# Group sums of a graph layer: messages as stationary fp32 operand, a one-hot of 64 nodes as moving one

**Profile.** The page is one execution under the profiler, slowest core; times in us unless marked ns, Lnnn a source line. Parts: engine busy times, 40 slices in busy tenths (PEclk is TensorE's granted clock), DMA queues, the critical chain, the costliest instruction groups (busy, mean ns, idle before and its releaser), DMA issues.

```text
span 881.6 us, 15169 instructions
## 1 busy us (share of the span) xinstructions
PE 826.4 (94%) x5349; PEld 686.1 (78%) x5349; DVE 573.4 (65%) x1033; ACT 329.0 (37%) x677; POOL 252.4 (29%) x241
## 2 busy tenths in 40 slices
PE   2999999999999999897899999999968999999994
PEld 1989999888888888786688777777746888788883
DVE  4889999354224244466799999999944521232587
ACT  2521212312113100142698888888833321211110
POOL 2000000000000000134777777777700000244453
PEclk9999999999999999999899999999967999999997
DMA  6201001001001121067988888888710110110244
GB/s 209 48 0 49 1 0 49 1 1 48 1 1 59 38 68 52 28 212 260 290 247 245 244 247 237 247 248 238 229 35 25 49 48 0 48 48 20 65 143 129
DMA packets 56582, 92.71 MB, mean 105 GB/s; under 512 B 6132, under 2 KB 27880, under 8 KB 56526
## 3 DMA queue, kind: packets, MB, share of 16 engines
q0 software_dynamic: 13360, 43.79, 17.0%
q1 hardware_dynamic: 37598, 37.82, 13.7%
q10 hardware_dynamic: 5568, 10.36, 3.3%
HBM read 81.53 MB, written 10.42 MB: 104 GB/s over the span
## 4 chain that ended last, share of the span: by engine, by line
PE 66%; DVE 11%; POOL 11%; issue 8%; DMA 3%; DVEq 1%; ACT 1%; SPq 0%; ACTq 0%; POOLq 0%
PE ps L1228 35%; PE ps L1261 13%; POOL gathered L465 10%; PE ps L1302 5%; PE ps L1301 5%; DVE m_lo L1001 3%; PE ps L1221 3%; DVE gathered L994 3%; DMA gathered<-p_table,srcI 1%; DMA p_table<-va 1%; PE ps L1266 1%; PE ps L1255 1%; DVE Racc L1012 1%; PE ps L1363 1%; PE ps L1362 1%
## 5 line engine op out<-in xcount | busy, mean ns | idle before, releaser
L465 POOL DMA_INDIRECT gathered<-p_table,srcI x166 | 172.8, 1041 | 59.4 <-issue 50.0
L453 POOL TENSOR_TENSOR xt<-x,h 128x512 f32<-128x512 f32 x10 | 13.2, 1324 | 382.7 <-ACT h L621 382.7
L1261 PE MATMUL ps<-hot_dst,hot_src 128*128 128x128 f16 x1830 | 115.1, 221 | 5.1 <-DVE hot_src L885 5.1
L1261 PEld LDWEIGHTS ps<-hot_dst,hot_src 128*128 128x128 f16 x1830 | 104.3, 98 | 10.5 <-DVE hot_src L885 8.9
L994 DVE TENSOR_TENSOR gathered<-ps,gathered 128x1024 f32<-128x1024 f32 x83 | 100.5, 1211 | 2.2 <-DMA gathered<-p_table,srcI 2.2
L1001 DVE SCALAR_TENSOR_TENSOR m_lo<-gathered,m_hi 128x1024 fp32r<-128x1024 f32 x83 | 100.6, 1212 | 0.0
L885 DVE TENSOR_SCALAR hot_src<-iota,srcF 128x1280 f16<-128x1280 f16 x183 | 100.1, 547 | 0.0
L641 ACT ACTIVATE m_hi<-gathered 128x1024 fp32r<-128x1024 f32 x83 | 88.0, 1061 | 30.7 <-DVE gathered L994 30.4
L1302 PE MATMUL ps<-u_lo,AT_r 128*128 128x512 f32 x200 | 77.8, 389 | 0.0
L1301 PE MATMUL ps<-u_hi,AT_r 128*128 128x512 f32 x200 | 77.8, 389 | 0.0
L1349 PE MATMUL ps<-W1b_hi,eaT_hi 128*128 128x512 f32 x166 | 73.1, 440 | 1.1 <-DVE eaT_lo L988 0.8
(11 more groups left out here) (263 smaller groups left out, 1696.2 us busy)
## 6 DMA issues: line engine op xcount, KB each, us to landing
ea<-in_edge_attr SPq DMA_DIRECT2D x83, 128.0 KB, 3.6
stage<-in_L_gnn_W_ih SPq DMA_DIRECT2D x3, 1024.0 KB, 5.2
stage<-in_L_gnn_W_hh SPq DMA_DIRECT2D x3, 1024.0 KB, 5.9
gathered<-p_table,srcI POOLq DMA_INDIRECT x166, 4.1
h_stash<-h ACTq DMA_DIRECT2D x10, 256.0 KB, 4.1
p_table<-va ACTq DMA_DIRECT2D x10, 256.0 KB, 4.1
xh_stash<-xt SPq DMA_DIRECT2D x10, 256.0 KB, 8.9
te<-h_stash SPq DMA_DIRECT2D x10, 256.0 KB, 2.9
```

Source lines behind the costliest of these rows:

```text
L465: pool.indirect_dma_start(out=gathered[b][:, j * D:(j + 1) * D], out_offset=None, in_=p_table[:, :], in_offset=bass.IndirectOffsetOnAxis(a ...
L1261: pe.matmul(A[:, s * P:(s + 1) * P], hot_src[j][:, s * P:(s + 1) * P], hot_dst[j][:, :], start=False, stop=False)
```

**Starting point.**

| what | value |
|---|---|
| time, median of 3 runs | 883.26 us (882.53 to 883.46) |
| profiled execution | 883.44 us, span 881.6 us |
| busy over the span | PE 826.4 us, DVE 573.4 us, ACT 329.0 us, POOL 252.4 us |
| edge stage | about 421 to 662 us |
| m_lo (VectorE, 128x1024) | 83 of 1212 ns |
| addition of gathered rows (VectorE, 128x1024) | 83 of 1211 ns |
| one-hot on ScalarE | 166 of 392 ns (apart) and one of 401 ns a pair (hot) |
| sums: m_hi x one-hot, m_lo x one-hot (TensorE) | 166 records of 410 ns, 166 of 403 ns |

**Task.**

```python
m_in = jnp.concatenate([h[src], edge_attr], axis=1)
m = jax.nn.relu(m_in @ W1.T + b1) @ W2.T + b2
agg = jax.ops.segment_sum(m, dst, num_segments=h.shape[0])
gi = agg @ W_ih.T + b_ih
gh = h @ W_hh.T + b_hh
...
h_new = (1.0 - z) * n + z * h
```

**Change tried.** The messages stay one fp32 tile (m). Each 128x128 block of them is the stationary operand of a true fp32 matmul, and the one-hot of 128 edges x 64 nodes is the moving one, so that four matmuls of 64 columns per tile take the place of two of 512, and the sums come out with features on the partitions: no copy to SBUF and no transposes behind them. VectorE makes the one-hots of a group of six tiles in one instruction, in place of ScalarE's two steps per pair, and adds half as wide a window to Racc twice as often. Two PSUM banks take turns. The sums of pair n-1 are made in step n, before they were those of n-2. There is a sixth buffer for gathered rows. The loop for the left-over tile is changed alike, with 128 nodes.

```diff
-NG = 14
-GT = 12
+GT = 6
+NG = -(-ET // GT)
 GP = GT // 2
+W = 64
 NPAIR = (ET - 1) // 2
 PAIRS_OF = [min(GP, NPAIR - g * GP) for g in range(NG)]
-BASE_MAX = NP - P
+BASE_MAX = NP - W
 NW = 10
-GB = 5
+GB = 6
...
-                act.activation(m_hi[n % MB][:, :], gathered[n % GB][:, :], ACT.Relu).then_inc(S["m_hi"], 1)
-
-            def distances(n):
-                if n:
-                    act.wait_ge(S["hot_made"], n)
-                for j in range(2):
-                    act.activation(apart[:, j * P:(j + 1) * P], iota[:, :], ACT.Abs,
-                                   bias=dstR[:, 2 * n + j:2 * n + j + 1], scale=-1.0).then_inc(S["apart_made"], 1)
-
-            def one_hot(n):
-                act.wait_ge(S["apart_made"], 2 * (n + 1))
-                act.activation(hot[n % MB][:, :], apart[:, :], ACT.Relu, bias=1.0, scale=-1.0)\
-                   .then_inc(S["hot_made"], 1)
-
-            def take_window(g):
-                act.wait_ge(S["summed"], min(GP * (g + 1), NPAIR))
-                if g >= 2:
-                    act.wait_ge(S["R_T"], g - 1)
-                act.activation(Rtmp[g % 2][:, :], bank[4], ACT.Copy).then_inc(S["R_out"], 1)
+                act.activation(m[n % MB][:, :], gathered[n % GB][:, :], ACT.Relu).then_inc(S["m_made"], 1)
...
-            def lo_of_messages(n):
-                dve.wait_ge(S["m_hi"], n + 1)
-                if n >= MB:
-                    dve.wait_ge(S["summed"], n - MB + 1)
-                dve.scalar_tensor_tensor(m_lo[n % MB][:, :], gathered[n % GB][:, :], 0.0, m_hi[n % MB][:, :].bitcast(f32),
-                                         ALU.max, ALU.subtract).then_inc(S["m_lo"], 1)
+            def one_hots(g):
+                if g >= 2:
+                    dve.wait_ge(S["summed"], GP * (g - 1))
+                t = 2 * PAIRS_OF[g]
+                dve.tensor_tensor(hot[g % 2][:, 0:t * W].rearrange("p (t n) -> p t n", t=t),
+                                  iota[:, 0:W].unsqueeze(1).to_broadcast([P, t, W]),
+                                  dstR[:, g * GT:g * GT + t].unsqueeze(2).to_broadcast([P, t, W]),
+                                  ALU.is_equal).then_inc(S["hot_made"], 1)
 
             def add_window(g):
                 base = dve.value_load(tab2[0:1, 2 + g:3 + g], min_val=0, max_val=BASE_MAX)
-                dve.wait_ge(S["R_T"], g + 1)
+                dve.wait_ge(S["summed"], min(GP * (g + 1), NPAIR))
                 if g:
                     dve.wait_ge(S["R_added"], g)
                 else:
                     dve.wait_ge(S["racc_zero"], 1)
-                o = Racc[:, :, bass.ds(base, P)]
-                dve.tensor_tensor(o, bank[5].rearrange("p (k n) -> p k n", k=KC), o, ALU.add).then_inc(S["R_added"], 1)
+                o = Racc[:, :, bass.ds(base, W)]
+                dve.tensor_tensor(o, bank[4 + g % 2][:, 0:KC * W].rearrange("p (k n) -> p k n", k=KC), o, ALU.add)\
+                   .then_inc(S["R_added"], 1)
...
+            one_hots(0)
             for n in range(NPAIR):
                 add_gathered(n)
-                if n:
-                    lo_of_messages(n - 1)
+                if n % GP == 1 and n // GP + 1 < NG:
+                    one_hots(n // GP + 1)
                 if n + 3 < NPAIR:
                     lo_of_edges(n + 3)
-                if n >= GP + 2 and (n - 2) % GP == 0:
-                    add_window((n - 2) // GP - 1)
-            lo_of_messages(NPAIR - 1)
+                if n >= GP and n % GP == GP - 1:
+                    add_window(n // GP - 1)
+            add_window(NG - 2)
...
             def sum_messages(n):
                 g, i = n // GP, n % GP
-                pe.wait_ge(S["m_lo"], n + 1)
-                pe.wait_ge(S["hot_made"], n + 1)
-                if i == 0 and g:
-                    pe.wait_ge(S["R_out"], g)
+                pe.wait_ge(S["m_made"], n + 1)
+                if i == 0:
+                    pe.wait_ge(S["hot_made"], g + 1)
+                    if g >= 2:
+                        pe.wait_ge(S["R_added"], g - 1)
                 for j in range(2):
-                    h = hot[n % MB][:, j * P:(j + 1) * P]
-                    pe.matmul(bank[4], h, m_hi[n % MB][:, j * D:(j + 1) * D], start=i == 0 and j == 0, stop=False)
-                    last = pe.matmul(bank[4], h, m_lo[n % MB][:, j * D:(j + 1) * D],
-                                     start=False, stop=i == PAIRS_OF[g] - 1 and j == 1)
+                    h = hot[g % 2][:, (2 * i + j) * W:(2 * i + j + 1) * W]
+                    for b in range(KC):
+                        last = pe.matmul(bank[4 + g % 2][:, b * W:(b + 1) * W],
+                                         m[n % MB][:, j * D + b * P:j * D + (b + 1) * P], h,
+                                         start=i == 0 and j == 0 and b == 0,
+                                         stop=i == PAIRS_OF[g] - 1 and j == 1 and b == KC - 1)
                 last.then_inc(S["summed"], 1)
-
-            def turn_window(g):
-                pe.wait_ge(S["R_out"], g + 1)
-                if g:
-                    pe.wait_ge(S["R_added"], g)
-                for b in range(KC):
-                    last = pe.transpose(bank[5][:, b * P:(b + 1) * P], Rtmp[g % 2][:, b * P:(b + 1) * P], ident[:, :])
-                last.then_inc(S["R_T"], 1)
...
-                if n >= GP + 2 and (n - 2) % GP == 0:
-                    turn_window((n - 2) // GP - 1)
-                if n >= 2:
-                    sum_messages(n - 2)
+                if n >= 1:
+                    sum_messages(n - 1)
```

More of the change, by code:

```diff
@@ L143, in build_gnn @@
         window = misc("window", [P, NW], f32)
-        tab2 = misc("tab2", [1, 32], i32)
+        tab2 = misc("tab2", [1, 48], i32)
         sums = misc("sums", [P, 3, NT], f32)
@@ L203, in build_gnn @@
         in_m = inside(0, 24)
-        m_hi = [in_m(f"m_hi{j}", [P, 2 * D], f32r) for j in range(MB)]
-        m_lo = [in_m(f"m_lo{j}", [P, 2 * D], f32r) for j in range(MB)]
+        m = [in_m(f"m{j}", [P, 2 * D], f32) for j in range(MB)]
+        gathered = [in_m("gathered0", [P, 2 * D], f32)]
         Racc = inside(24, 22)("Racc", [P, KC, NP], f32)
@@ L210, in build_gnn @@
         eaT_lo = [edge(f"eaT_lo{j}", [P, 2 * P], f32r) for j in range(MB)]
-        hot = [edge(f"hot{j}", [P, 2 * P], f32r) for j in range(MB)]
-        apart = edge("apart", [P, 2 * P], f32)
-        Rtmp = [edge(f"Rtmp{j}", [P, D], f32) for j in range(2)]
+        hot = [edge(f"hot{j}", [P, GT * W], f32) for j in range(2)]
+        x_hot = edge("x_hot", [P, P], f32)
         ones_f = edge("ones_f", [P, P], f32)
         diag = [edge(f"diag{j}", [P, P], f32) for j in range(2)]
-        zeros = edge("zeros", [P, D], f16)
         RT_lo = inside(0, 20)("RT_lo", [P, KC, NP], f32r)
@@ L231, in build_gnn @@
         in_xs = Part(x_at, 20 * KB)
-        gathered = [in_xs(f"gathered{j}", [P, 2 * D], f32) for j in range(GB)]
+        gathered += [in_xs(f"gathered{j}", [P, 2 * D], f32) for j in range(1, GB)]
         tmps = part(12 * KB)
@@ L267, in build_gnn @@
             u_lo u_whole sums_made
-            ea_T ea_hi ea_lo q_done q_used m_hi m_lo apart_made hot_made summed racc_zero
-            R_out R_T R_added RT_hi RT_lo diag_made cntb_done cntb_out agg_done agg_f agg_hi agg_lo
-            x_ea x_idx x_gathered x_T x_hi x_lo x_q x_add x_m_hi x_m_lo x_hot x_summed x_R_out x_R_T x_R_added
+            ea_T ea_hi ea_lo q_done q_used m_made hot_made summed racc_zero
+            R_added RT_hi RT_lo diag_made cntb_done cntb_out agg_done agg_f agg_hi agg_lo
+            x_ea x_idx x_gathered x_T x_hi x_lo x_q x_add x_m x_hot x_summed x_R_added
             r_done r_sum r_made n_done n_hn n_mul n_bias n_sum n_made z_done z_sum z_gate z_diff z_mul
@@ L453, in _ @@
                 pool.tensor_tensor(xt[:, n, :], x1[:, n, :], h2[:, n, :], ALU.add).then_inc(S["xh_made"], 1)
-            pool.memset(zeros[:, :], 0.0)
             pool.memset(Racc[:, :, :], 0.0).then_inc(S["racc_zero"], 1)
@@ L462, in _ @@
                 if n >= GB:
-                    pool.wait_ge(S["m_lo"], n - GB + 1)
+                    pool.wait_ge(S["m_made"], n - GB + 1)
                 for j in range(2):
@@ L470, in _ @@
             rest = Rest(pool)
-            pool.wait_ge(S["m_lo"], NPAIR - GB + 1)
+            pool.wait_ge(S["m_made"], NPAIR - GB + 1)
             with pool.Fori(0, rest.windows) as w:
@@ L687, in _ @@
             for n in range(NPAIR):
-                if n >= GP + 2 and (n - 2) % GP == 0:
-                    take_window((n - 2) // GP - 1)
                 if n + 3 < NPAIR:
                     hi_of_edges(n + 3)
-                distances(n)
                 relu_messages(n)
-                one_hot(n)
             rest = Rest(act)
@@ L698, in _ @@
             act.wait_ge(S["summed"], NPAIR - MB + 1)
-            act.wait_ge(S["R_T"], NG - 1)
             with act.Fori(0, rest.windows) as w:
@@ L705, in _ @@
                     act.wait_ge(S["x_add"], v + 1)
[L706 to L709, removed]
```

(27 more changed lines are left out.)

**Predicted.** TensorE alone was to bound the edge loop, at 3.35 us a pair against 2.7: about 55 us more over 83 pairs, about 4 us less in the tail, giving 933 us, range 910 to 952.

**Effect.** The edit cost 5.3% of the run time.

The kernel takes 929.41 us (median of 4 runs, 928.84 to 931.8) where the kernel before takes 882.89 us beside it: the ratio is 1.0533, with a 95% interval of 1.0512 to 1.0554, so it is 5.3% slower. The profiled execution has a span of 927.5 us, 45.9 us more than before.

The account below looks back on a forecast made before the run.

Parts of the forecast that it names:

- What set the pace before: Edge stage before the change: TensorE (219 of 224 us busy) and VectorE (220.5 of 224) are both full.
- The cost of an fp32 product with few moving columns: Edge sums on TensorE: weight loads set the pace, sixteen fp32 records a pair at 0.105 us take 1.7 us.
- The group of 39 columns: Trace before: two fp32 records 0.23 us apart, seemingly at half clock; estimated at 0.11 us at full clock.
- about 55 us more in the loop: Edge loop: TensorE takes 3.35 us a pair against 2.7, over 83 pairs about 55 us more.
- 4 us less behind it: Tail behind the last edge, 18 us: loses m_lo, two copies and two turnings, about 4 us.
- The way to the other side: Edge loop: sums take 0.9 us, TensorE 2.5 us a pair, kernel about 863 us; chance for faster 0.07.
- The mechanism named for it: Edge sums on TensorE: weight loads hide and 64 columns cost half of 128, so sums take 0.9 us.
- The 1.25 us: GpSimd in the edge loop: each gather takes 1.25 us, setting the same pace as TensorE at 2.5 us a pair.

**Why the prediction was right.**

The prediction, 933 us in a range of 910 to 952 with a chance of 0.92 for slower, held: 929.4 us.

**What set the pace before.** It said that TensorE and VectorE were both full in the edge stage. Both were busy for nearly all of it: 219 and 220.5 of 224 us. So relief on VectorE alone could not make up for a longer TensorE: after the change VectorE is busy for only 160 of the loop's 279 us, and TensorE for 278.5.

It left out GpSimd, which was as full. Its gathers before the change, in the 210 us from 430 to 640 us:

```profile
L465 POOL DMA_INDIRECT gathered<-p_table,srcI x155 | 162.2, 1046 | 47.2 <-issue 47.2
```

They waited for no buffer, and a gather took 1.35 us in the mean ((162.2 + 47.2) / 155), so two of them took 2.70, where the pair took 2.74. The chain that ended last runs in this window for 40% through the gathers, for 25% through issue (time in which an engine waited for nothing that the profile shows), for 24% through VectorE and for less than 10% through TensorE. The three engines were nearly level. This did not spoil the forecast, because after the change TensorE alone sets the pace.

**The cost of an fp32 product with few moving columns.** This is the main cause of the measured outcome. A true fp32 product is two records of TensorE, each with a load of its own, and with 64 moving columns each record is paced by its load of 128 stationary columns. The prediction read this from two small groups of the trace before, fp32 products of 39 and of 128 columns, and put a record at 0.105 us and sixteen at 1.7; measured were 0.108 and 1.73. So a pair of tiles exchanges 0.93 us of four float32r matmuls of 512 columns for 1.73 us of sixteen fp32 records, and takes 3.35 us, as forecast.

The runs showed the cause from four sides. With the moving columns halved to 32 the kernel took 929.0 us, and with 128 columns and otherwise the whole computation 930.5 us: columns are not it. With the stationary operands cut to 64 columns and the same count of records it took 886.8 us, with records at 0.062 us: it goes by the size of the stationary operand, and is no fixed cost of a record. With messages and one-hots in float32r, where a product is one record and the low parts of the messages are left out, it took 859.3 us: the second record of each product costs 70 us here.

One step was less sure than it turned out. The group of 39 columns had its two records 0.23 us apart, and the prediction took 0.11 for it at full clock, because the durations looked like half the clock. The row of that stretch (7 to 12 us) gives a granted clock of 1.00, which it did not weigh. The changed kernel bears its reading out. Behind the loop, at a granted clock of 0.50 (704 to 706 us), eight fp32 records follow at 0.23 us (704.00 to 705.87):

```profile
704.00 2.08 PE L1398 MATMUL ps<-x_hot,m 128*128 128x128 f32 x8 [1.55 <-ACT m L681]
705.87 2.73 PE L1337 MATMUL ps<-hot,m 128*128 128x64 f32 x16
```

The Trainium skill, "TensorE: Matmul & The Clock Gate", section "LDWEIGHTS (loading the stationary operand)", gives columns / 1.2 ns for a load, 107 ns for 128 columns and 53 for 64, and says that the contraction length doesn't matter. The 0.108 us agree, at a granted clock of 1.00; the record at 64 columns was 0.062, somewhat more than 53 ns, and at a granted clock of 0.50 the records above, with 128 columns, were 0.23 apart. The Trainium skill, "FP8 and Floating Point Precision", section "TensorE Precision Notes", counts four passes for true fp32. The traces show two records per product. At 128 moving columns each took 0.111 us, which two passes of 128 columns at 2.4 GHz would fit (256 / 2.4 = 107 ns, an estimate of mine), but the load of 128 columns fits it as well, so no run here shows the passes.

**The sum.** Forecast were about 55 us more in the loop and 4 us less behind it. Measured were 51.4 more and 6.2 less, so both terms erred to the long side, by 3.6 and 2.2 us. The loop had been 227.6 us, 2.74 us for each of its 83 pairs, where the prediction took 2.7, which makes some 3 us over the loop; it is 279.0 now, 3.36 each. The tail gained more than forecast: behind the left-over tile m_lo and two rounds of copying a window and transposing it are gone, and one pair of sums less waits there. Here TensorE had run at a granted clock near half of full (0.53 in that stretch before).

**The way to the other side.** It said that with sums at half the cost TensorE would need 2.5 us a pair, that the gathers at 1.25 us each would set the same pace, and that the kernel would then take about 863 us. The float32r kernel, in which the number of records is halved, is that case: 2.48 us a pair, gathers every 1.25 us, 859.3 us. The mechanism named for it, loads that hide behind the streaming, doesn't happen with fp32 products of 32 to 128 columns. The 1.25 us was read from one gather, where the mean before was 1.35; with 2.70 us a pair nothing would have been left to gain in the loop. That the gathers fell to 1.25 with the change was luck for this step; what had lengthened them was not tested.

Not tried: the old order of operands with the low part of the messages left out. So it stays open how much of the float32r kernel's gain comes from the exchange of operands, and how much from dropping that part.

**What to carry to other kernels.**

Before the large tensor becomes the stationary operand, count the records: products x (2 for fp32, 1 for float32r) x the time of one record, which with 128 stationary columns was 0.108 us in fp32 and 0.101 in float32r. From 32 to 128 moving columns an fp32 product cost 0.21 to 0.22 us, so narrowing the moving operand bought nothing. And look first at whether the engine that is to get the work is already full: here 146 us of busy time taken from VectorE and ScalarE bought nothing against 51 us more on TensorE's path. Look at the gathers too: an engine with 76% busy time (170 of 224 us) was full, since the issue of each gather took another 0.30 us.

**What the runs showed that was not expected.**

- The record of a matmul says little of what it streams: it lasted 276 ns (median) with 32 moving columns, 275 with 64 and 275 with 128, and only with 64 stationary columns fell to a mean of 225. The distance of starts (0.106, 0.108, 0.111 and 0.062 us) tells the cost.
- Cutting the stationary operands of the sums to 64 columns gave back less than its shorter records: a pair became 0.51 us shorter (3.35 - 2.84), where 16 x (0.108 - 0.062) = 0.74. The other 0.23 lies at the seams with the tiles of 128 columns. The first sum started 0.32 us after the matmul before it, where it was 0.23, and its load did not start ahead as it did with 128 columns. The transposes behind the sums, with a load of 128 columns again, started 0.15 us after the last sum (an estimate: 523.66 + 15 x 0.062 to 524.74), and the product behind them 0.20 us later, where it was 0.14. This last 0.06 can't be put down to the shape: in the float32r kernel, whose stationary tiles all have 128 columns, it was 0.19 to 0.20 too, and in the kernel before 0.13 to 0.20.
